# Norm bias times weights: from scaled sums to plain fp32 matmuls, with two small jobs moved to GpSimd

### What does this kernel compute?

```python
xn = layernorm(x) * norm_scale + norm_bias
q, k, v = xn @ Wq + bq, xn @ Wk + bk, xn @ Wv + bv
mask = (src_mask == 1)[:, :, None]
k, v = where(mask, -inf, k), where(mask, 0.0, v)
q, k = softmax(q, axis=-1), softmax(k, axis=2)      # per head; k over the rows
attn = einsum('bhse,bhsd->bhed', k, v)
y = einsum('bhtd,bhed->bhte', q, attn)
scale, shift = split(silu(emb) @ film_emb_W + film_emb_b, 2)
h = layernorm(y, film_norm_scale, film_norm_bias) * (1 + scale) + shift
out = x + silu(h) @ film_out_W + film_out_b
```

### Which lines change?

- `nb` is spread by ScalarE over 128 columns per chunk (`nb_rows`), and the k and q bias rows are four accumulating fp32 matmuls of `nb_rows` against the raw weights. The scaled copies of the weights and their sums are gone. The rows of k now stand ahead of the first k projection, those of q behind the first q projection.
- The v part is 16 fp32 matmuls of the raw weights against the columns of `nb`, instead of 4 against ones.
- The split of emb goes from VectorE to GpSimd (tile 5), the masked rows too (tile 6), there as one operation instead of four.
- Eleven 128x128 matmuls of the identity stand on TensorE around the first transpose of the vectors.
- VectorE copies the first vectors ahead of the first normalize.

```diff
-            def nb_sum(n, w, chunks=range(1, C)):
-                for c in chunks:
-                    ...
-                    g.tensor_tensor(nbW[w][:, 0, :], nbW[w][:, 0, :], nbW[w][:, c, :], ALU.add).then_inc(nbsum_s, 1)
+            def split_emb():
+                pool.wait_ge(emb_ready, B)
+                g.memset(emb_wide[:, :, :, :], 0.0).then_inc(emb_s1, 1)
+                g.tensor_copy(emb_hl[:, :, 0, :], emb_g[:, :, :]).then_inc(emb_s1, 1)
+                ...
+            def cv_masked():
+                pool.wait_ge(cv_s, 2)
+                g.tensor_tensor(cvm[:, :, :],
+                                same_head[:, :, :].rearrange("p h d -> p (h d)").unsqueeze(1).broadcast_to([P, C, P]),
+                                cv_c[:, :].unsqueeze(2).broadcast_to([P, C, P]), ALU.mult).then_inc(cvm_s, C)
...
                     rstd_x(2, 0)
-                    nb_sum(1, "q")
                     rstd_x(3, 1)
                     q_shift(0, 0)
-                    nb_sum(2, "v", range(1, 2))
...
-                    if b == 0 and i == 2:
-                        nb_sum(2, "v", range(2, C))
+                    if b == 0 and i == 5:
+                        split_emb()
+                    if b == 0 and i == 6:
+                        cv_masked()
...
-            def nb_times(w):
-                ...
-                    a.activation(nbW[w][:, c, :], w_raw[w][:, c, :], ACT.Copy,
-                                 scale=nb_c[:, c:c + 1]).then_inc(nbW_s, 1)
+            def nb_broadcast():
+                act.wait_ge(vec_ready, 1)
+                for c in range(C):
+                    a.activation(nb_rows[:, c, :], ones[:, :], ACT.Copy, scale=nb_c[:, c:c + 1]).then_inc(nb_rows_s, 1)
...
             stats(0, 0, 0)
+            dve.wait_ge(vecT, 1)
+            v.tensor_copy(vec_c[:, 0:2 * C], PS[:, 7, 0:2 * C]).then_inc(vec_ready, 1)
             normalize(0, 0, 0)
             stats(0, 1, 1)
-            dve.wait_ge(vecT, 1)
-            v.tensor_copy(vec_c[:, 0:2 * C], PS[:, 7, 0:2 * C]).then_inc(vec_ready, 1)
...
-            def bias_rows(n, w, bank):
-                pe.wait_ge(nbsum_s, (n + 1) * (C - 1))
-                nc.tensor.matmul(PS[:, bank, :], ones[:, :], nbW[w][:, 0, :], start=True,
-                                 stop=True).then_inc(cps_done, 1)
+            def bias_rows(w, bank):
+                for c in range(C):
+                    pe.wait_ge(w_in[w][c], 16)
+                    last = nc.tensor.matmul(PS[:, bank, :], nb_rows[:, c, :], w_raw[w][:, c, :], start=c == 0,
+                                            stop=c == C - 1)
+                last.then_inc(cps_done, 1)
+            def warm(n):
+                for _ in range(n):
+                    nc.tensor.matmul(PS[:, 1, 0:P], ident[:, :], ident[:, :], start=True, stop=True)
...
             pe.wait_ge(ident_s, 2)
+            warm(5)
             pe.wait_ge(vec01_in, 32)
             nc.tensor.transpose(PS[:, 7, 0:2 * C], vec_rows, ident[0:2 * C, 0:2 * C]).then_inc(vecT, 1)
+            warm(6)
             transpose_z(0, 0, 0)
...
                     transpose_z(0, 1, 1)
+                    pe.wait_ge(nb_rows_s, C)
+                    bias_rows("k", 6)
...
                     project_q(0, 0)
-                    pe.wait_ge(consts, 1)
+                    bias_rows("q", 7)
                     project_k(1, 1)
-                    bias_rows(0, "k", 6)
                     transpose_z(0, 2, 0)
                     project_q(1, 1)
-                    bias_rows(1, "q", 7)
...
-                        pe.wait_ge(nbsum_s, 3 * (C - 1))
+                        pe.wait_ge(w_in["v"][0], 16)
                         for j in range(C):
-                            last = nc.tensor.matmul(PS[:, 5, j:j + 1], nbW["v"][:, 0, j * P:(j + 1) * P],
-                                                    ones[:, 0:1], start=True, stop=True)
+                            for c in range(C):
+                                last = nc.tensor.matmul(PS[:, 5, j:j + 1], w_raw["v"][:, c, j * P:(j + 1) * P],
+                                                        nb_c[:, c:c + 1], start=c == 0, stop=c == C - 1)
```

More of the change, by code:

```diff
@@ L116, in cond_block @@
         bkq_b = {"k": z32[:, 8, :], "q": z32[:, 9, :]}
-        nbW = {"k": z32[:, 4:8, :], "q": eq[:, 4:8, :], "v": k32[:, 4:8, :]}
+        nb_rows = z32[:, 4, :].rearrange("p (c t) -> p c t", c=C)
         vec_rows = z32[0:2 * C, 12, 0:P]
@@ L141, in cond_block @@
         vec01_in, qsum_s, en_ready = sem("vec01_in"), sem("qsum_s"), sem("softmax_q")
-        vecT, vec_ready, nbW_s, nbsum_s, cps_done, ckq_s, cv_s = (
-            sem(n) for n in ("vecT", "vec_ready", "nb_times_w", "nb_sum", "c_ps_done", "ckq_s", "cv_s"))
+        vecT, vec_ready, nb_rows_s, cps_done, ckq_s, cv_s = (
+            sem(n) for n in ("vecT", "vec_ready", "nb_rows_s", "c_ps_done", "ckq_s", "cv_s"))
         next_in = [sem("next_x_in_0"), sem("next_x_in_1")]
@@ L335, in w_low_parts @@
                                     ALU.subtract).then_inc(wo_low, 1)
-            def nb_sum(n, w, chunks=range(1, C)):
-                for c in chunks:
-                    pool.wait_ge(nbW_s, n * C + c + 1)
-                    pool.wait_ge(nbsum_s, n * (C - 1) + c - 1)
-                    g.tensor_tensor(nbW[w][:, 0, :], nbW[w][:, 0, :], nbW[w][:, c, :], ALU.add).then_inc(nbsum_s, 1)
+            def split_emb():
+                pool.wait_ge(emb_ready, B)
+                g.memset(emb_wide[:, :, :, :], 0.0).then_inc(emb_s1, 1)
+                g.tensor_copy(emb_hl[:, :, 0, :], emb_g[:, :, :]).then_inc(emb_s1, 1)
+                pool.wait_ge(emb_s1, 2)
+                g.tensor_tensor(emb_hl[:, :, 1, :], emb_g[:, :, :], emb_hl[:, :, 0, :].bitcast(F32),
+                                ALU.subtract).then_inc(emb_s1, 1)
+                g.tensor_copy(emb_hl[:, :, 2, :], emb_g[:, :, :]).then_inc(emb_s1, 1)
+                g.tensor_copy(emb_hl[:, :, 3, :], emb_wide[:, :, 0, :]).then_inc(emb_s1, 1)
+            def cv_masked():
[3 more added lines that the diff above has]
+                                cv_c[:, :].unsqueeze(2).broadcast_to([P, C, P]), ALU.mult).then_inc(cvm_s, C)
             for b in range(B):
@@ L457, in scale_v @@
             def scale_v():
-                act.wait_ge(nbW_s, 3 * C)
+                act.wait_ge(w_in["v"][0], 16)
                 for c in range(C):
@@ L472, in high_parts @@
                         a.activation(Wh[w][:, c, :], w_raw[w][:, c, :], ACT.Copy).then_inc(w_high, 1)
-            def nb_times(w):
+            def nb_broadcast():
+                act.wait_ge(vec_ready, 1)
                 for c in range(C):
-                    if w == "v" and c == 0:
-                        act.wait_ge(w_in[w][0], 16)
-                    a.activation(nbW[w][:, c, :], w_raw[w][:, c, :], ACT.Copy,
-                                 scale=nb_c[:, c:c + 1]).then_inc(nbW_s, 1)
+                    a.activation(nb_rows[:, c, :], ones[:, :], ACT.Copy, scale=nb_c[:, c:c + 1]).then_inc(nb_rows_s, 1)
             for b in range(B):
@@ L504, in _ @@
                 if b == 0:
+                    nb_broadcast()
                     zT_high(0, 0)
@@ L510, in _ @@
                     high_parts("q")
-                    nb_times("k")
-                    nb_times("q")
                     z_keep(2, 0)
                     zT_high(2, 0)
-                    nb_times("v")
                     act.wait_ge(emb_in, 16)
@@ L538, in _ @@
                     if b == 0 and i == 2:
-                        act.wait_ge(nbsum_s, C - 1)
-                        act.wait_ge(cps_done, 1)
+                        act.wait_ge(cps_done, 2)
                     if b and i == 2:
@@ L769, in _ @@
                     stats(b, 2, 0)
[L771 to L776, removed]
                     normalize(b, 2, 0)
@@ L817, in _ @@
                     v.tensor_tensor(cv_c[:, :], PS[:, 5, 0:C], bv_c[:, :], ALU.add).then_inc(cv_s, 1)
[L818 to L822, removed]
                     zT_low(b, 4, 0)
@@ L826, in _ @@
                     q_out(3, 1)
[L828 to L835, removed]
                 with dve.Fori(2 if b == 0 else 1, TILES // 2 - 1) as pair:
```

### What did one profiled run look like?

One profiled execution on the slowest core, in us unless ns is written; L12 is line 12 of the kernel. 1 busy time (PEld: TensorE's weight loads), 2 busy tenths in 40 slices (PEclk: granted clock), 3 DMA queues, 4 the chain that ended last, 5 costly groups with the idle time before them and its releaser, 6 DMA issues.

```text
span 493.9 us, 7682 instructions
## 1 busy us (share of the span) xinstructions
PE 463.5 (94%) x2360; PEld 378.5 (77%) x2360; DVE 336.4 (68%) x592; ACT 231.4 (47%) x449; POOL 279.7 (57%) x326
## 2 busy tenths in 40 slices
PE   4986999998879999999999999999989999999997
PEld 3765788886757777788888878888867787788885
DVE  5779988886878744555565788888788552555553
ACT  5873333332757642655542443333446752355553
POOL 2466544445578621777793244444377980587772
PEclk9999999999989999999999999999999999999999
DMA  8701111101032310233432111111100000043333
GB/s 255 258 23 43 29 37 42 42 23 46 27 97 84 116 58 1 77 122 130 133 130 94 42 47 39 42 42 42 42 1 1 2 0 1 13 137 127 129 129 106
DMA packets 19395, 34.73 MB, mean 70 GB/s; under 512 B 2572, under 2 KB 2600, under 8 KB 19368
## 3 DMA queue, kind: packets, MB, share of 16 engines
q1 hardware_dynamic: 19352, 34.38, 21.7%
q10 hardware_dynamic: 16, 0.00, 0.0%
HBM read 25.99 MB, written 8.39 MB: 70 GB/s over the span
## 4 chain that ended last, share of the span: by engine, by line
PE 78%; DVE 11%; POOL 4%; ACT 3%; issue 3%; DVEq 1%; DMA 1%; ACTq 0%; POOLq 0%
PE PS L1028 20%; PE PS L1030 20%; PE PS L1029 20%; PE PS L1034 8%; PE PS L1242 5%; PE PS L1193 2%; PE PS L1270 1%; POOL z_low L395 1%; POOL k L401 1%; DVE xs L685 1%; DVE colbuf L706 1%; ACT z L648 1%; DVE colbuf L869 1%; PE PS L1178 1%; PE PS L1180 1%
## 5 line engine op out<-in xcount | busy, mean ns | idle before, releaser
L648 ACT ACTIVATE z<-PS,filmB,filmA 128x128 f32<-128x128 f32 x128 | 48.1, 457 | 67.8 <-PE PS L1034 67.8
L360 POOL TENSOR_TENSOR exp_q<-exp_q,rq 128x512 f32<-128x512 f32 x28 | 29.4, 1050 | 72.1 <-DVE rq L723 72.1
L395 POOL TENSOR_TENSOR z_low<-z,z_high 128x512 fp32r<-128x512 f32 x32 | 44.3, 1390 | 20.1 <-ACT z_high L573 20.1
L497 ACT ACTIVATE exp_q<-eq 128x512 f32<-128x512 f32 (+1 forms) x32 | 20.2, 633 | 75.2 <-PE PS L1034 57.2
L1028 PE MATMUL PS<-Wk_high,zT_high 128*128 128x512 f32 x128 | 53.9, 421 | 0.1
L1028 PE MATMUL PS<-Wo_high,ek_high 128*128 128x512 f32 x128 | 53.0, 414 | 1.0 <-POOL ek_low L421 0.8
L1028 PE MATMUL PS<-Wq_high,zT_high 128*128 128x512 f32 x128 | 52.8, 412 | 0.0
L981 DVE TENSOR_TENSOR z<-PS,z 128x512 f32<-128x512 f32 x32 | 22.1, 691 | 44.5 <-PE PS L1030 44.5
L421 POOL TENSOR_TENSOR ek_low<-z,ek_high 128x512 fp32r<-128x512 f32 x30 | 38.7, 1289 | 24.2 <-ACT ek_high L654 24.1
L1028 PE MATMUL PS<-ek_high,z_high 128*128 128x512 f32 x128 | 51.6, 403 | 0.0
L1030 PE MATMUL PS<-Wk_high,zT_low 128*128 128x512 f32 x128 | 51.0, 398 | 0.0
(11 more groups left out here) (137 smaller groups left out, 1084.2 us busy)
## 6 DMA issues: line engine op xcount, KB each, us to landing
xs<-in_x SPq DMA_DIRECT2D x62, 256.0 KB, 2.7
out<-z SPq DMA_DIRECT2D x32, 256.0 KB, 2.0
z<-in_L_cond_film_emb_W SPq DMA_DIRECT2D x16, 256.0 KB, 2.8
k<-in_L_cond_Wk SPq DMA_DIRECT2D x4, 256.0 KB, 4.6
k<-in_L_cond_Wq SPq DMA_DIRECT2D x4, 256.0 KB, 6.6
eq<-in_L_cond_Wv SPq DMA_DIRECT2D x1, 1024.0 KB, 8.0
eq<-in_L_cond_film_out_W SPq DMA_DIRECT2D x1, 1024.0 KB, 8.3
z<-in_x SPq DMA_DIRECT2D x2, 256.0 KB, 4.3
```

Source lines behind the costliest of these rows:

```text
L360: g.tensor_tensor(heads(es[:, :]), heads(es[:, :]), per_head(rq[:, u, :]), ALU.mult).then_inc(en_ready, 1)
L395: g.tensor_tensor(z_l[:, i % RING, :], z32[:, i, :], z_h[:, i % RING, :].bitcast(F32), ALU.subtract).then_inc(zl_ready, 1)
L648: a.activation(s32[:, u, c * P:(c + 1) * P], PS[:, 6, c * P:(c + 1) * P], ACT.Silu, bias=filmB[:, c, b:b + 1], scale=filmA[:, c, b:b + 1]) ...
```

### How fast was the old version?

| what | us |
|---|---|
| median of 3 runs | 495.73 (495.09 to 495.98) |
| the profiled execution: time, span of the core | 495.95, 493.9 |
| TensorE busy (PE) | 463.5 (94%) |
| VectorE busy (DVE) | 336.4 (68%) |
| GpSimd busy (POOL) | 279.7 (57%) |
| ScalarE busy (ACT) | 231.4 (47%) |

### Did it help?

New time over old: 1.0027, so close to no change.

The changed kernel takes 496.88 us (median of 20 runs, 495.41 to 498.64), beside 495.70 us (494.9 to 496.91, 20 runs) for the kernel before. The ratio is 1.0027, with a 95% interval of 1.0016 to 1.0038: slower by about 1.3 us.

A forecast was written before the change was run, and what follows sets the result against it. TensorE and VectorE alternately bound the first 53 us, so the sixth tile's transposes decide. Delays of 2.5 us, +0.3 at the fourth tile, +2.2 after the v part and +1.3 at the end gave 497.0 us, between 494.2 and 499.8.

The forecast's parts named there:

- Six more fp32 matmuls of 0.87 us, 5.2 us, in a queue: k and q bias rows: four fp32 matmuls each instead of one add 5.2 us where TensorE has work queued.
- The small matmuls bring the faster level early and return some 2.2 us: Before the first bias rows: eleven small matmuls may bring TensorE's faster level, returning some 11 x 0.2 = 2.2 us.
- TensorE ends the third k projection about 2.5 us late; +0.3 us at the fourth tile, +2.2 us at the fifth, +1.3 us at the sixth: Running delay: 5.2 less 2.2, shorter VectorE and GpSimd work, v part adding 3.0 us, then some 1 us recovered.
- Without the emb split some 1 us is recovered before GpSimd's softmax work binds: After the v part: emb split off VectorE (2.9 us) recovers some 1 us, leaving about +1.3 us at the end.
- The strongest way to the other side: TensorE's additions fall into waits VectorE no longer causes, emb split's 2.9 us come off whole: 494.3 us; faster had 0.26.

### Why was the prediction right?

Forecast were 497.0 us and a slower kernel; measured were 496.88 us and a ratio of 1.0027 (1.0016 to 1.0038), 1.3 us more. The main cause is work added to TensorE in a stretch where it had a queue: the bias rows as four fp32 matmuls each, and a v part of 32 issues instead of 8. With one chunk of four in the k and q rows the kernel took 492.38 us (ratio 0.9932, 4.7 us less than the changed kernel); with one chunk of four in the v part it took 493.66 us (0.9958, 3.4 us less); both leave out three quarters of the sum in question. Either addition alone is more than the whole loss. The eleven small matmuls and the moves to GpSimd give part back. Each of these prices is uncertain by about 1 us. Tiles are named by their index, counted from 0.

Point by point:

- "Six more fp32 matmuls of 0.87 us, 5.2 us, in a queue." Right: the k and q rows take 3.44 and 3.43 us on the chain of waits, 0.86 us a matmul, and leaving three quarters out took off 4.7 us. VectorE, freed of its sums, waited 5.54 us for TensorE at the tile i = 2. The Trainium skill, "FP8 and Floating Point Precision", section "TensorE Precision Notes", says that true fp32 takes four passes through the array; the trace agrees, with 0.86 us against 0.23 us for a matmul of the split parts of the same size, 3.7 times.
- "The small matmuls bring the faster level early and return some 2.2 us." Right: without them the first k projection started 2.06 us later, at 13.97 us instead of 11.91 us, and the kernel took 499.84 us (ratio 1.0081, 2.7 us more).
- "TensorE ends the third k projection about 2.5 us late; +0.3 us at the fourth tile, +2.2 us at the fifth, +1.3 us at the sixth." That projection's last matmul came 2.04 us later (29.66 against 27.62 us), the transposes of the three tiles 0.44, 2.18 and 1.57 us. The v part took 3.73 us, where 4.0 us were expected, and VectorE waited 3.19 us for its end; TensorE's own wait at the fifth tile shrank from 2.01 to 0.92 us.
- "Without the emb split some 1 us is recovered before GpSimd's softmax work binds." Between the fifth and the sixth tile 0.61 us were recovered (2.18 less 1.57). In that execution TensorE's own queue ended last, at 54.60 us, since ten matmuls behind the v part were issued 0.43 us apart; GpSimd's softmax product and the normalize that follows its rstd (ended at 54.16 us) were just ahead of it. With the v part spread so that the clock stayed at 1.00, TensorE waited 1.91 us for GpSimd's softmax product, and 1.00 us was recovered, 2.16 less 1.16: the step holds as it was put, apart from the half-rate stretch. With the masked rows and the emb split back on VectorE the transposes started 1.50 us later and the kernel took 498.32 us (1.0050, 1.1 us more).
- Not foreseen: the half-rate stretch at the v part. Behind the 32 issues the granted clock fell from 1.00 to 0.50, the lower of TensorE's two levels, and ten matmuls were issued 0.43 us apart instead of 0.23. With the 32 issues in four groups of 8 between projection matmuls the clock stayed at 1.00 and the kernel took 495.69 us (ratio 0.9997, 1.5 us less than the changed kernel), as fast as the kernel before. In the profiled execution only 0.41 us of that is to be seen; in the profile of the kernel with eleven more matmuls at the second FiLM product the stretch came earlier and cost 1.9 us. By the medians its price is as large as the whole net loss. That the forecast came within 0.1 us of the median without it is in part luck. The rows cost 4.7 us where 5.2 us were expected, and the small matmuls gave back 2.7 us where 2.2 us were expected, both in the kernel's favour, though by less than the uncertainty. And the medians of both kernels depend on a second half-rate stretch that was not foreseen either, told in the last paragraph of this section.
- The strongest way to the other side, 494.3 us with all additions in waits, failed at its first step: TensorE had too few waits left. Its waits on the normalized tiles went from 7.1 us in five cases (two of them at the very start) to 1.9 us in two, on the softmax of q from 3.0 to 0.6 us.

The account by these runs: +4.7 us for the rows, +3.4 us for the v part, -2.7 us for the small matmuls and -1.1 us for the moves make +4.3 us. Measured are +1.3 us. The difference of 3.0 us would be what the rest of the change gave back, above all the removed part (scaled copies of the weights on ScalarE, sums of 2.0 us for k on VectorE and of 7.9 us for q and v on GpSimd, and VectorE's wait of 2.49 us for the k rows). This is not shown: the rest was not run by itself, its size is as uncertain as four prices of about 1 us each, and it takes them to add up, which was not tried.

That the profiled execution of the changed kernel is 0.5 us shorter than that of the kernel before comes from another place: behind a wait of 3 us of TensorE in front of the second FiLM product (its matmuls of the split emb), the kernel before ran at the lower clock (0.58 from 140 to 144 us) and lost 1.61 us, the changed one did not. That turns 1.54 us behind into 0.07 us ahead; the other 0.4 us come behind 477 us, at the end of the execution. With eleven more matmuls in that wait the changed kernel took 495.45 us (ratio 1.0005, 1.1 us less), and no run lay above 497 us. How often each kernel meets this stretch is not shown, but some stretch at the lower clock is the rule for the kernel before: of its 36 runs beside the experiments only two have a mean granted clock of 1.00, and they are the two shortest (494.2 and 494.4 us). So the loss of 1.3 us is one of kernels as they run, stretches included; what it would be without any was not measured.

### What carries over to other kernels?

A sum that is folded into TensorE's matmuls is free only where TensorE has no queue; here a chunk of raw fp32 weights costs 0.86 us a matmul, nearly four times a matmul of the split parts, and it delayed the tiles behind it. Many tiny matmuls in a row can cost twice: their issues (0.12 us each here), and the half clock that came with them here. Spread between large ones the same work took 1.5 us less by the medians, of which the profiles show 0.4 us. And for differences of a few tenths of a per cent two single profiles can stand the wrong way round; compare them up to the first place where the same work takes a different time in each, and take the sum from many runs. Look at the single runs too: where they fall into groups, a median can lie where no run does.

### What did the runs show of the hardware?

- TensorE's record counts it as busy while 32 one-column issues run (6.00 of 6.00 us from 38 to 44 us), yet the clock fell during them in one execution (0.85 from 38 to 44 us) and right behind them in another (0.73 from 44.0 to 44.5 us, 0.50 behind that). With groups of 8 between projection matmuls it stayed at 1.00 there.
- The granted clock shows nothing of the start: in the kernel before, the window of 9.7 to 14.4 us reads 1.00 while its matmuls are issued 0.43 us apart, as they are where 0.52 is read. The Trainium skill, "TensorE: Matmul & The Clock Gate", section "Seeing it yourself", says that the clock's events in a trace have been observed to be unreliable; the trace agrees for this window, and here the spacing of equal matmuls is the safer sign.
- A cast of 128x16 elements took VectorE 0.99 us at 49.69 us while GpSimd worked on two 128x512 operands, and one of the same shape 0.16 us at 52.61 us, as GpSimd's operation ended (52.66 us): six times as long for the same tiny operation. On GpSimd the first of them took 0.20 us. The Trainium skill, "GPSIMD Engine Reference", section "8. Key points", says that GpSimd shares its interfaces to the on-chip memory with VectorE and contends with VectorE's instructions that have two inputs there or run in a two-port mode. The trace agrees that they contend; the cast has one input, and whether it ran in such a mode no run shows.
